# A new front for an RWKV and attention kernel: v centred after its projection, paired mixes, own banks for k and r, V of batch 0 spread by TensorE

**Profiler page.** How to read it: one execution, slowest core, us unless ns; L and a number is a source line. 1 busy time by engine, 2 the same in 40 slices (tenths; PEclk the granted TensorE clock), 3 DMA queues, 4 the chain that set the end, 5 groups by cost and what they waited for, 6 DMA issues and landing times.

```text
span 156.8 us, 2078 instructions; the slowest of 8 cores (152.4 to 156.8 us)
## 1 busy us (share of the span) xinstructions
PE 134.1 (85%) x790; PEld 97.5 (62%) x790; DVE 113.9 (73%) x193; ACT 45.9 (29%) x111; POOL 63.8 (41%) x64
## 2 busy tenths in 40 slices
PE   0269999999999999999944783999997999997993
PEld 0158899899999889876630312585441475472681
DVE  1693989760049999999999999995866796063931
ACT  0420400240204523420850104534101417151750
POOL 3740002010599999999999928000002200020000
PEclk9999999965999999999996598699999999999999
DMA  4889960299301992536710000000000000000001
GB/s 138 155 216 329 333 232 0 77 223 235 139 0 49 299 219 41 190 111 241 230 39 0 0 0 0 0 4 0 0 0 0 0 2 0 4 0 33 0 33 67
DMA packets 8000, 14.27 MB, mean 91 GB/s; under 512 B 947, under 2 KB 1715, under 8 KB 7990
## 3 DMA queue, kind: packets, MB, share of 16 engines
q1 hardware_dynamic: 7990, 14.14, 30.9%
HBM read 13.08 MB, written 1.05 MB: 90 GB/s over the span
## 4 chain that ended last, share of the span: by engine, by line
PE 46%; DVE 28%; POOL 11%; DMA 5%; ACT 4%; issue 3%; SPq 1%; POOLq 0%; DVEq 0%
PE PS L841 15%; DVE BV L570 9%; DVE BV L680 6%; PE PS L853 5%; DMA W<-in_w 5%; PE PS L865 5%; PE PS L973 5%; PE PS L981 4%; POOL BV L384 3%; POOL BV L379 3%; PE PS L1026 2%; DVE PS L573 2%; DVE PS L570 2%; DVE BST L576 2%; POOL BV L389 1%
## 5 line engine op out<-in xcount | busy, mean ns | idle before, releaser
L841 PEld LDWEIGHTS PS<-MX,W 128*128 128x128 f32 x256 | 32.1, 206 | 3.3 <-issue 2.2
L841 PE MATMUL PS<-MX,W 128*128 128x128 f32 x256 | 33.5, 292 | 0.0
L317 POOL TENSOR_SCALAR RS<-MV 128x1 f32<-128x1 f32 x8 | 2.8, 350 | 62.2 <-DVE MV L578 62.0
L384 POOL TENSOR_TENSOR BV<-KE,VB 128x1008 f32<-128x1008 f32 x8 | 20.5, 2559 | 0.0
L680 DVE TENSOR_TENSOR_SCAN BV<-PS,BV 128x512 f32<-128x512 f32 x16 | 18.6, 1204 | 0.4 <-POOL BV L389 0.3
L379 POOL TENSOR_TENSOR BV<-KT,VB 128x1008 f32<-128x1008 f32 x8 | 18.7, 2336 | 0.0
L570 DVE TENSOR_TENSOR BV<-BV,PS 128x2048 f32<-128x2048 f32 x8 | 18.2, 2280 | 0.2
L570 DVE TENSOR_TENSOR PS<-PS,SX 128x512 f32<-128x512 f32 x10 | 6.8, 694 | 12.0 <-PE PS L865 12.0
L836 PE MATMUL PS<-ID,XN 128*128 128x128 f32 x16 | 3.6, 364 | 10.7 <-DVE XN L582 7.4
L930 PE MATMUL PS<-BV,HEAD 128*32 128x512 f32 x64 | 9.2, 646 | 3.2 <-DVE BV L570 3.1
L952 PE MATMUL PS<-W,OT 128*128 128x512 f32 x16 | 8.8, 703 | 2.2 <-DVE OT L570 2.2
(11 more groups left out here) (127 smaller groups left out, 225.7 us busy)
## 6 DMA issues: line engine op xcount, KB each, us to landing
W<-in_w SPq DMA_DIRECT2D x8, 1024.0 KB, 8.1
VB<-scr_v SPq DMA_DIRECT2D x8, 256.0 KB, 6.2
W<-in_w SPq DMA_DIRECT2D x1, 576.0 KB, 7.6
X<-in_x SPq DMA_DIRECT2D x2, 256.0 KB, 3.0
CT<-in_ctx SPq DMA_DIRECT2D x2, 256.0 KB, 13.2
scr_v<-VT SPq DMA_DIRECT2D x2, 256.0 KB, 2.1
out<-M SPq DMA_DIRECT2D x4, 128.0 KB, 1.7
WL<-in_wl SPq DMA_DIRECT2D x1, 256.0 KB, 9.5
```

The source lines that it names most:

```text
L384: po.tensor_tensor(ve, KE[:, b, m, 0:N2 - 1].unsqueeze(1).to_broadcast([P, S, N2 - 1]), VB[:, b, :, N2:L - 1], ALU.mult).then_inc(g_s[b], 1)
L841: mm = pe.matmul(o, l, r, start=i == 0, stop=i == len(pairs) - 1)
```

**Old kernel.**

| what | value |
|---|---|
| time, median of 3 runs | 159.1 us (158.71 to 160.87) |
| the profiled execution: its time; its span | 158.63 us; 156.8 us |
| busy in the span: TensorE, VectorE, ScalarE, GpSimd | 134.1, 113.9, 45.9, 63.8 us |
| chain that ended last, by engine | PE 46%, DVE 28%, POOL 11%, DMA 5%, ACT 4% |
| GpSimd products of k and v (L379, L384), 8 + 8 of them | mean 2336 and 2559 ns of one |
| GpSimd additions (L389), 4 | mean 2335 ns |
| VectorE scans (L680), 16 | mean 1204 ns |
| TensorE score matmuls by head (L930), 32 columns of the array each, 64 records | busy 9.2 us together, mean 646 ns of one |
| TensorE mixes (L865), 33 rows of the array each, 80 records | busy 10.4 us together, mean 299 ns of one |

**Reference program.**

```python
# x: [b, l=128, e=512]; h = 32 heads of s = 16; state comes with the context
xa  = layernorm(x)
sx  = concat([state[:, 1:2] - xa[:, :1], xa[:, :-1] - xa[:, 1:]], axis=1)
xxx = tanh((xa + sx * maa_x) @ maa_w1).reshape(b, l, 5, 32)
xxx = einsum('blfd,fde->blfe', xxx, maa_w2)                  # the five mixes
xk, xw, xv, xr, xg = xa + sx * (maa_stack + xxx)
w = exp(-exp(time_decay + tanh(xw @ td_w1) @ td_w2))
r, k, v, g = xr @ Wr.T, xk @ Wk.T, xv @ Wv.T, silu(xg @ Wg.T)
for t in range(l):                                           # the recurrence, each head
    a = k[t][:, None] * v[t][None, :]
    out[t] = r[t] @ (u * a + s)
    s = a + w[t][:, None] * s
og = (out - mean(out)) / sqrt(var(out) + 1e-5) * gn_w + gn_b # by head
x1 = x + og * g @ Wo.T
... # a second norm, shift and feed-forward (Wfk, Wfr, Wfv)
... # instance norm and cross attention of 512 over the context; then the output
```

**Modification.** The order of the mixes becomes v, k, w, r, g. Their matmuls go in pairs, one on array rows 0 to 32 and one on rows 64 to 96, alternating, into two banks; the low-rank product is split in three steps of TensorE. v is projected with Wv as it came, and the mean over its head's channels is taken from it afterwards (a matmul with SAME and a subtraction on VectorE). For batch 0 the spread form of v, VB, is made by four TensorE matmuls of 32 rows and four copies out of PSUM; batch 1 still goes through DRAM. w, k and r, and g have streams and banks of their own. All four additions of batch 0 are done by VectorE, all four of batch 1 by GpSimd (two and two before). The variance is laid out as [time, head], 128x32, the Newton steps run on that, and TensorE turns the root back. The nine warm-up matmuls become 24, three at a time in eight places. The orders of all engines are new; that of TensorE is shown.

```diff
 ORDER_PE = (
-    "a0:1 a1:1 a0:1 a1:1 a0:1 warm:1 a1:1 a0:1 p0:4 a1:1 p0:1 a0:1 p0:1 a1:1 a0:1 p0:4 p1:1 p0:1 p1:2 a0:1 a1:1 p1:1 "
-    "p0:2 wol:1 p0:2 p1:1 p0:1 a1:1 p1:1 p0:2 own0:1 s0:1 p1:4 f0:1 p1:3 s0:1 p1:3 s0:2 p1:2 f0:1 s0:1 own1:1 s0:1 "
-    "s1:1 c0:4 s1:1 c0:1 f1:2 s1:2 c0:4 s1:1 c0:1 s1:1 c0:7 c1:4 l0:2 c1:1 l0:3 c1:12 l0:5 l1:5 l0:1 l1:6 "
+    "warm:5 a0:1 warm:1 a1:1 warm:1 a0:4 warm:1 a1:1 v0:4 a1:1 v0:1 a1:1 a0:1 a1:1 vb:1 w0:1 vb:1 w0:1 kr0:4 a0:1 "
+    "a1:1 kr0:4 v1:2 w1:1 v1:2 w1:1 v1:1 a1:1 wol:1 g0:1 s0:1 kr1:2 own0:1 kr1:2 g1:1 s0:1 g0:1 g1:1 g0:2 g1:1 kr1:1 "
+    "g1:1 f0:1 s0:1 kr1:1 f0:1 kr1:1 s0:2 kr1:1 s0:1 own1:1 s0:1 s1:1 f1:1 c0:4 f1:1 s1:1 c0:1 s1:4 c0:3 s1:1 c0:2 "
+    "c1:4 c0:4 c1:1 c0:3 c1:6 l0:1 c1:2 l0:1 c1:4 l0:3 l1:1 l0:2 l1:3 l0:1 l1:1 l0:2 l1:2 l0:1 l1:4 "
 )
...
-POOL_ADDS = ((1, 3), (1, 3))
+POOL_ADDS = ((), (0, 1, 2, 3))
 ACT_NORM = (0,)
-WARM_UPS = 9
+WARM_UPS = (3,) * 8
 F32 = mybir.dt.float32
...
 W_V, W_K, W_R, W_G, W_O, W_FK, W_FR, W_FV = range(8)
...
         def project_bank(b, f):
-            return BANK_R[b] if NAMES[f] == "r" else BANK_P[b]
+            return BANK_R[b] if NAMES[f] in "kr" else BANK_P[b]
+        def mix_bank(b, f):
+            return (BANK_M, BANK_R)[f % 2][b]
...
-                po.tensor_tensor(KE[:, b], WT[:, b, :, ODD], KT[:, b, :, EVEN], ALU.mult).then_inc(g_s[b], 1)
-                yield
                 for m in range(C4):
                     k = C4 * b + m
                     bv = BV[:, k % NBV]
                     vo, ve = bv[:, 0, :, 1:N2], bv[:, 1, :, 1:N2]
-                    w.wait_ge(d_vb[b], 64)
+                    if b == 0:
+                        w.wait_ge(a_vb, 2)
+                        w.wait_ge(v_vb, 2)
+                    else:
+                        w.wait_ge(d_vb, 64)
+                    w.wait_ge(a_kt[b], 1)
                     if k >= NBV:
                         b2, m2 = divmod(k - NBV, C4)
...
                     po.tensor_tensor(vo, KT[:, b, m, 0:N2 - 1].unsqueeze(1).to_broadcast([P, S, N2 - 1]),
                                      VB[:, b, :, 0:N2 - 1], ALU.mult).then_inc(g_s[b], 1)
                     yield
-                    w.wait_ge(g_s[b], 2)
+                    if m == 0:
+                        w.wait_ge(a_w[b], 3)
+                        w.wait_ge(g_k, 11)
+                        po.tensor_tensor(WP[:, b, :, 1:N2], WT[:, b, :, 0:N2 - 1], WT[:, b, :, N2:L - 1],
...
+            def stream_vb():
+                for r in range(2):
+                    w.wait_ge(p_vb, r + 1)
+                    ac.activation(VB[:, 0, 8 * r:8 * r + 4].rearrange("p s t -> p (s t)"), PS[:, BANK_SUM, :],
+                                  ACT.Copy).then_inc(a_vb, 1)
+                    yield
...
-            def stream_wv():
-                w.wait_ge(d_w[W_V], 16)
-                dv.tensor_reduce(WVM[:], W[:, W_V].rearrange("p e (s h) -> p e h s", s=S), AX_X, ALU.add).then_inc(v_wv, 1)
-                yield
-                for ec in range(C4):
-                    wv = W[:, W_V, ec].rearrange("p (s h) -> p s h", s=S)
-                    w.wait_ge(v_wv, 1)
-                    stt(wv, WVM[:, ec].unsqueeze(1).to_broadcast([P, S, H]), -1.0 / S, wv, ALU.mult,
-                        ALU.add).then_inc(v_wv, 1)
-                    yield
...
+            def stream_v(b):
+                w.wait_ge(p_v[b], 2)
+                mean = PS[:, BANK_P[b], 0:L].unsqueeze(1)
+                tt(VT[:, b], VT[:, b], mean.to_broadcast([P, C4, L]), ALU.subtract).then_inc(v_d[b], 1)
+                yield
+            def stream_vb():
+                for r in range(2):
+                    w.wait_ge(p_vb, r + 1)
+                    dv.tensor_copy(VB[:, 0, 8 * r + 4:8 * r + 8].rearrange("p s t -> p (s t)"),
+                                   PS[:, BANK_DECAY, :]).then_inc(v_vb, 1)
                     yield
...
...
                 stt(tp, tp, THIRD[0], t, ALU.subtract, ALU.mult).then_inc(n, 1)
                 yield
                 w.wait_ge(n, 10)
-                stt(yp, tp, THIRD[1], y, ALU.add, ALU.mult).then_inc(n, 1)
-                yield
-                w.wait_ge(n, 11)
+                stt(ROOT[:, b].rearrange("t (c h) -> t c h", c=C4), tp.unsqueeze(1).to_broadcast([L, C4, H]), THIRD[1],
...
                     size = DM if part == 2 else 64 + DM
+                    bank, at = (BANK_P[b], (part - 1) * L) if part else (BANK_M[b], 0)
                     for ec in range(C4):
-                        w.wait_ge(v_m0[b], ec + 1)
-                        mm = pe.matmul(PS[0:size, BANK_M[b], part * L:(part + 1) * L],
-                                       W1[:, ec, part * P:part * P + size], M0[:, b, ec], start=ec == 0, stop=ec == C4 - 1)
-                mm.then_inc(p_low[b], 1)
-                yield
+                        w.wait_ge(v_m0[b], ec + 3)
+                        mm = pe.matmul(PS[0:size, bank, at:at + L], W1[:, ec, part * P:part * P + size], M0[:, b, ec],
+                                       start=ec == 0, stop=ec == C4 - 1)
+                    if part != 1:
+                        mm.then_inc(p_low[b], 1)
+                    yield
                 w.wait_ge(d_w2, 32)
-                for f in range(NF):
-                    w.wait_ge(a_xx[b], 2)
-                    if f:
-                        w.wait_ge(v_ma[b], f)
-                    at = 64 * (f % 2)
+                for f0 in range(0, NF, 2):
+                    pair = [f for f in (f0, f0 + 1) if f < NF]
+                    w.wait_ge(a_xx[b], 2 if f0 == 0 else 4)
+                    if f0:
+                        w.wait_ge(v_ma[b], 4 if f0 == 2 else 6)
+                    if f0 == 4:
+                        w.wait_ge(a_w[b], 2)
                     for ec in range(C4):
-                        mm = pe.matmul(PS[:, BANK_M[b], ec * L:(ec + 1) * L],
-                                       W2[at:at + DM + 1, f // 2, ec * P:(ec + 1) * P], low_rank(b, f), start=True, stop=True)
-                    mm.then_inc(p_mix[b], 1)
-                    yield
...
+            def project(b, name, done):
+                f, wi = NAMES.index(name), "vkrg".index(name)
                 w.wait_ge(d_w[wi], 16)
-                if wi == W_V:
-                    w.wait_ge(v_wv, 1 + C4)
-                w.wait_ge(v_ma[b], f + 1)
+                w.wait_ge(v_ma[b], 2 * f + 2)
                 for m in range(C4):
                     mm = out_chunk(PS[:, project_bank(b, f), m * L:(m + 1) * L],
                                    [(W[:, wi, ec, m * P:(m + 1) * P], MX[:, b, f, ec]) for ec in range(C4)])
...
+            def stream_v(b):
+                w.wait_ge(a_xx[b], 4)
+                yield from project(b, "v", p_v[b])
+                w.wait_ge(a_v[b], 1)
+                w.wait_ge(a_k, 1)
+                out_chunk(PS[:, BANK_P[b], 0:L], [(SAME[:], VT[:, b, m]) for m in range(C4)]).then_inc(p_v[b], 1)
+                yield
+            def stream_vb():
+                w.wait_ge(v_d[0], 1)
+                w.wait_ge(g_k, 10)
+                w.wait_ge(p_warm, 1)
+                for r in range(2):
+                    if r:
+                        w.wait_ge(a_vb, 1)
+                        w.wait_ge(v_vb, 1)
+                    for i, bank in enumerate((BANK_SUM, BANK_DECAY)):
+                        rows = slice(H * (2 * r + i), H * (2 * r + i) + H)
+                        mm = pe.matmul(PS[:, bank, :], flat(HEAD[rows]), flat(VT[rows, 0]), start=True, stop=True)
+                    mm.then_inc(p_vb, 1)
+                    yield
...
+            def stream_kr(b):
+                w.wait_ge(v_ma[b], 8)
+                yield from project(b, "k", p_kp[b])
+                w.wait_ge(a_kt[b], 1)
+                yield from project(b, "r", p_r[b])
...
-                o = PS[:, BANK_M[b], 0:L]
+                o = PS[:, BANK_M[b], 0:H]
                 w.wait_ge(a_f[b], 2)
                 w.wait_ge(g_k, 13)
                 pe.matmul(o, ONE_ROW[:], EPS_ROW[:], start=True, stop=False)
                 w.wait_ge(a_sq[b], 1)
                 for m in range(C4):
-                    mm = pe.matmul(o, SAME[:], KT[:, b, m], start=False, stop=m == C4 - 1)
+                    mm = pe.matmul(o, KT[:, b, m], SAME[:, 0:H], start=False, stop=m == C4 - 1)
                 mm.then_inc(p_var[b], 1)
+                yield
+                w.wait_ge(v_nw[b], 11)
+                pe.matmul(PS[:, BANK_M[b], 3 * H:3 * H + L], ROOT[:, b], ID[:], start=True, stop=True).then_inc(p_var[b], 1)
                 yield
```

More of the change, by code:

```diff
@@ L154, in rwkv_attention_kernel @@
         BV = sb("BV", [P, NBV, 2, S, N2])
-        NY, NT_ = [sb(n, [P, NB, L]) for n in ("NY", "NT_")]
+        NY, NT_ = [sb(n, [L, NB, H]) for n in ("NY", "NT_")]
+        ROOT = sb("ROOT", [L, NB, P])
         CT = sb("CT", [P, NB, E])
@@ L177, in rwkv_attention_kernel @@
         BANK_X = ((5, 4), (7, 6))
-        scr_v = nc.dram_tensor("scr_v", (NB, P, C4 * L), F32, kind="Internal").ap()
```

(107 more changed lines are left out.)

153 lines of the change are left out of this document (74 added, 79 removed), and 17 rows, old and new, of tables (ORDER_ACT, ORDER_DVE).

**After the run.** The edit saved 5.8% of the run time.

The changed kernel takes 149.8 us (median of 4 runs, 149.02 to 155.88) where the kernel before takes 159.7 us in the runs beside it: a ratio of 0.9415, 95% interval 0.9368 to 0.9462. The profiled execution took 149.76 us. "More" is the difference of the medians from 149.8 us; the ratio to the kernel before is given too, since by it the difference can come out up to about 1 us smaller.

A forecast was written before the change was run, and what follows sets the result against it. VectorE and GpSimd together were taken to set the pace. With k and the first scan 3.5 us earlier (6 with the full clock) and 1.5 to 2 us from the recurrence, about 6 us gained: 153.0 us, range 148.5 to 159.0.

The forecast's parts named there:

- k 3.5 us earlier, or 6 with the full clock: Front ahead of the recurrence: k and the first scan come 3.5 us earlier, or 6 with the full clock.
- Mixes: TensorE ahead of k: if pairs of mixes overlap, six cost some 3.3 us in place of 7.2 (-3.9).
- Warm-up matmuls in the middle: TensorE ahead of k: the warm-ups, which cost 2.20 us there, go into earlier gaps (-2.2).
- Spreading V and its mean: Added work in the front: the spreading of V adds some 2.1 us, the mean of v 0.5.
- The clock: k projection, 6.34 us at a low clock where v took 3.77: nothing counted, since the dip may only move.
- The centring of the weight: VectorE in the front loses the 3.70 us reduction of the weight and four subtractions, so v can be projected earlier.
- 1.5 to 2 us in the recurrence: Recurrence: some 3 us less on VectorE, only 1.5 to 2 counted, since GpSimd's twenty 2.34 us operations don't shrink.
- The stages behind shift along: Behind the recurrence: the stages shift along with its earlier end, for a gain of about 6 us.
- The way to the other side: Pairs don't overlap, low clock hits k again, bunched additions slow VectorE: 162 us; slower by over 2%, chance 0.10.

**Why the prediction was right on the direction and a third short on the size.**

The forecast was 153.0 us (148.5 to 159.0), measured 149.8. It expected about 6 us from an earlier start of the recurrence and a little from the recurrence itself.

**Main cause of the outcome.** On core 7, the recurrence (first scan to last product) ends 8.4 us earlier. This core had no half-clock episode, that is, no spell in which a busy TensorE is granted about half its clock; core 6, the slowest before, had one. On core 7 the recurrence starts 2.7 us earlier, and takes 52.7 us in place of 58.3. Its shortening is the larger part, and shows on all eight cores (57.7 to 58.8 us before, 52.7 to 53.0 now). It comes from a lighter list of VectorE, which fills it (56.9 us busy of 58.3, now 52.1 of 52.7). From the start-to-start times: 1.6 us of products of r, k and the decay and 1.8 us of batch 0's second shift and mix now stand outside it, the root's operations on 128x32 save 1.3, the additions 0.4, and idle time fell by 0.85. Of these only the root was undone by itself (with the old root the kernel took 151.8 us, 1.6 to 2.0 more); the 3.4 us that moved out are read from the rows and were not put back. That VectorE's list sets the pace was seen by loading it: with six useless products in it the kernel took 164.2 us.

The new division of the additions is what lets the lighter list pay: with the old one put back alone in the changed kernel the recurrence took 58.6 us again and the kernel 157.6 us, with no more work on either engine. It is not a gain of that size over the kernel before, whose four additions of VectorE took only 6.0 us together, and the new division alone in that kernel cost time (163.0 us). The parts don't add up; lists and division were fitted to each other.

**The mechanism of that.** In the trace, a VectorE addition with both operands in SBUF (128x1008) takes 1.2 us when it starts between two of GpSimd's products, and 3.33 us when it starts just after a GpSimd product of 2.3 us has started; GpSimd's next operation is held likewise. A product of 128x512 with two SBUF operands, put in six times, took 10.0 us together, and the kernel became 14.4 us slower. The changed kernel's four additions of VectorE took 5.7 us together (1.21, 2.02, 1.21 and 1.27). With the old division, in the same kernel, four took 10.1 us. The Trainium skill, page "SBUF — State Buffer", section "Who interferes with whom", says that a VectorE instruction with two SBUF inputs contends with a GpSimd instruction that reads SBUF. The 3.33 us here agree with that, and VectorE's products of 128x2048, with one input in PSUM, took 2.3 us beside a working GpSimd.

**k 3.5 us earlier, or 6 with the full clock.** Measured 2.8 us on core 7 and 7.4 on core 6. Term by term on core 6:
- Mixes: predicted -3.9, because matmuls of a pair overlap; measured -4.1. That reason was only a third of it: with the pairs issued one after the other k came 1.2 us later and the kernel took 151.1 us. The rest is one mix fewer ahead of k (1.09 us), mixes that stand together (two in a row 1.64 us, one by itself 1.09), and 0.66 us of half clock on the last two before (2.30 us in place of 1.64). So the size came out partly by luck. The Trainium skill, page "TensorEngine Tiling (Array Packing)", section "Theoretical Speedup", gives up to 2x for a contract dimension up to 64. Against two mixes in a row, this case shows 1.5x (1.64 to 1.09).
- Warm-up matmuls in the middle, to be moved into earlier gaps: predicted -2.2. Three of them stayed in the way (0.86 us), so -1.3. What was missed, and is worth as much: the low-rank products of batch 0 ran in 3.02 us, and all of them in 5.75 us in place of 8.24. With the early warm-ups taken out those 3.02 us became 5.56 and the kernel took 151.0 us, 1.2 more.
- Spreading V and its mean: predicted +2.6, measured 2.1 + 1.0.
- The clock: nothing was counted, as the dip might only move. It did not: k took 3.59 us in place of 6.34. With the 0.66 us on the mixes, this is 3.2 of the 4.6 us by which k gained more on core 6 than on core 7; the other 1.4 us stood before the episode, as core 6 had started its low-rank products 0.5 us later and taken 8.23 us for them where core 7 took 7.37. In the end core 6 gained 9.5 us and core 7 only 6.4.
- The centring of the weight, whose loss was to let v go earlier: before, it ended 0.3 us ahead of v on core 7, so it stood about level with TensorE's own work. With the warm-ups moved to the start in the kernel before, it ended at 22.9 us, v started at 23.0, and nothing was gained (161.8 us).

**1.5 to 2 us in the recurrence.** This step failed: measured were 5.6 us on core 7 and 5.0 on core 6. It took a product that VectorE started at 97.43 us for its last; the last started at 103.83 (core 6), so the stretch to be shortened was 6 us longer than thought and held the second shift and mix of batch 0. And it held that GpSimd, whose operations don't shrink, would keep most of the gain back. GpSimd had idle time to give: it was busy 46.0 of 58.3 us before and 48.6 of 52.7 in the changed kernel.

**The stages behind shift along.** They didn't in full. The recurrence ended 8.4 us earlier and core 7 only 6.4. Before, 3.8 us of the feed-forward of batch 0 ran on TensorE ahead of the recurrence's end; now it stands behind, as do VectorE's shift and mix. The new order behind the recurrence gives 1.5 us back (151.3 us with the old order), but put alone into the kernel before it cost 5.7 us (164.8 us).

**The way to the other side.** It had the additions bunched in batch 0 slow VectorE by a microsecond each. In the changed kernel it is the reverse: the old division is what slows it, by 6 to 8 us. In the kernel before the bunched additions did slow it: with the new division alone one addition took 3.79 us, and the recurrence 61.9 us in place of 58.3.

**What stays open.** Why the kernel before fell to half clock on single cores was not settled. It goes with the old front: in profiled executions of four kernels with it, 16 of 32 cores had an episode between 12 and 60 us (7 of them in the one with 21 warm-ups at the start); of seven kernels with the new front, 1 of 56. Early warm-ups aren't what avoids it: without them no core had one, and in the old front they came with 7 of 8 cores. Of the interleaved mixes this can't be said. The profiled execution without interleaving had no episode, but in its three others 8 of 24 cores took 4 to 8 us longer than their neighbours at a lower mean clock, and no trace shows when.

**What to carry to other kernels.**

Where VectorE and GpSimd share a stage, look at the time of one operation against its fastest like (1.2 against 3.3 us): the difference is what it meets, and its place in the list can matter as much as the amount of work. Undo each part of a bundle by itself and also put it alone into the old kernel; here three parts that cost 1.2 to 7.8 us to take out gained nothing or lost alone. And compare cores as well as kernels: a third of the gain at the slowest core (9.5 us, against 6.4 on another) came from what had delayed that core alone, most of it a spell of half clock.

**What the runs showed of the hardware that was not expected.**

- TensorE fell to its 1.2 GHz level in the middle of a fully busy stretch (0.53 and 0.62 granted, 32 to 40 us, on core 6), while cores 5 and 7 read 1.00 in the same windows.
- The clock column doesn't show the pace of the first microseconds. It read 1.00 in both of these windows, of the kernel without early warm-ups and of the changed one, core 7, where the same low-rank products took 5.56 and 3.02 us:

```profile
9.70:15.20 5.50, 5.50 (x26) 1.00 0.97 302
```

```profile
10.50:13.50 3.00, 3.00 (x26) 1.00 1.07 296
```

- Six products of 128x512 on VectorE, estimated at 3.7 us from its operations of about 0.6 us, took 10.0 us beside a working GpSimd, and the kernel became 14.4 us slower.
